# Attention moved between the router slots and the expert pairs, its results added beside the pairs, and the last segments routed singly

**Profiler page.** The page is one execution under the profiler, slowest core; times in us unless marked ns, Lnnn a source line. Parts: engine busy times, 40 slices in busy tenths (PEclk is TensorE's granted clock), DMA queues, the critical chain, the costliest instruction groups (busy, mean ns, idle before and its releaser), DMA issues.

```text
span 393.2 us, 9669 instructions
## 1 busy us (share of the span) xinstructions
PE 310.0 (79%) x2803; PEld 225.1 (57%) x2803; DVE 234.0 (60%) x1066; ACT 243.3 (62%) x837; POOL 181.3 (46%) x244
## 2 busy tenths in 40 slices
PE   0576789868872969999999999999999999998200
PEld 0454577646651647676766666676767676765100
DVE  4667888898947444666655666656466665555100
ACT  3337687889870356768677667676676767777000
POOL 4540344665567601454444445444545444455520
PEclk9989676998986679999999999999999999999855
DMA  6999931222222334666555555655556555540094
GB/s 185 351 358 318 270 96 66 99 84 82 76 95 102 110 102 124 189 180 182 163 145 159 155 159 165 180 155 167 162 155 190 148 156 169 152 117 0 2 143 71
DMA packets 59073, 58.82 MB, mean 150 GB/s; under 512 B 9498, under 2 KB 54663, under 8 KB 59020
## 3 DMA queue, kind: packets, MB, share of 16 engines
q1 hardware_dynamic: 49260, 39.19, 35.5%
q0 software_dynamic: 9760, 19.00, 15.7%
HBM read 34.93 MB, written 27.41 MB: 159 GB/s over the span
## 4 chain that ended last, share of the span: by engine, by line
PE 48%; DVE 17%; ACT 15%; issue 11%; POOL 2%; DMA 2%; SPq 0%; DVEq 0%; POOLq 0%; ACTq 0%
PE S L981 8%; DVE probs L606 5%; PE S L989 5%; PE B L959 4%; ACT probsT L773 4%; PE B L1002 4%; ACT probs L764 4%; PE B L1014 4%; PE Y L939 4%; ACT xn L716 4%; PE X L924 3%; PE B L962 3%; PE X L914 3%; PE X L850 2%; DVE st L435 2%
## 5 line engine op out<-in xcount | busy, mean ns | idle before, releaser
L412 POOL DMA_INDIRECT out<-xin,sidx x96 | 94.4, 983 | 119.1 <-DVE xin L582 98.6
L764 ACT ACTIVATE probs<-probs,nmax 128x128 f32<-128x128 f32 x256 | 100.1, 395 | 36.2 <-DVE nmax L606 36.1
L396 POOL DMA_INDIRECT rows<-xin,pos_i x64 | 62.0, 968 | 57.6 <-DVE pos_i L510 40.5
L606 DVE CUSTOM_DVE_ANT_0 probs<-S,causal 128x128 f32<-128x128 f32 x256 | 58.5, 284 | 27.7 <-PE S L981 27.5
L739 ACT ACTIVATE xT<-X 128x512 f32<-128x512 f32 x48 | 28.7, 597 | 37.7 <-PE X L914 37.6
L764 ACT ACTIVATION_READ_ACCUMULATOR probs<-probs,nmax 128x1 f32 x256 | 49.2, 192 | 0.0
L981 PE MATMUL S<-kblk,qT 32*128 32x256 f32 x256 | 37.5, 411 | 12.2 <-ACT qT L753 12.0
L989 PE MATMUL S<-ident,probs 128*128 128x128 f32 x256 | 44.9, 302 | 0.9 <-ACT probs L764 0.9
L989 PEld LDWEIGHTS S<-ident,probs 128*128 128x128 f32 x256 | 30.1, 151 | 18.0 <-issue 15.9
L773 ACT ACTIVATE probsT<-S 128x512 f32<-128x512 f32 x64 | 37.4, 584 | 2.1 <-PE S L989 2.0
L573 DVE TENSOR_SCALAR xin<-xin 128x256 f32<-128x256 f32 x96 | 36.1, 417 | 0.0
(11 more groups left out here) (146 smaller groups left out, 519.3 us busy)
## 6 DMA issues: line engine op xcount, KB each, us to landing
xin<-rows SPq DMA_DIRECT2D x96, 129.5 KB, 2.4
xin<-in_w SPq DMA_DIRECT2D x192, 64.0 KB
xin<-in_x SPq DMA_DIRECT2D x16, 512.0 KB, 8.7
rows<-pad SPq DMA_DIRECT2D x2, 2072.0 KB, 21.0
out<-att POOLq DMA_DIRECT2D x1, 1920.0 KB, 14.4
out<-xin,sidx POOLq DMA_INDIRECT x96, 3.0
rows<-xin,pos_i POOLq DMA_INDIRECT x64, 2.6
w_in_s<-in_w_in SPq DMA_DIRECT2D x1, 768.0 KB, 4.8
```

Source lines behind the costliest of these rows:

```text
L396: pool.indirect_dma_start(out=rows[:, :], out_offset=bass.IndirectOffsetOnAxis(ap=pos_i[:, n:n + 1], axis=0), in_=xin[:, k, r, :], in_offs ...
L412: pool.indirect_dma_start(out=out_rows[:, :], out_offset=bass.IndirectOffsetOnAxis(ap=sidx[:, s, t:t + 1], axis=0), in_=yb[:, s, t, :], in ...
L606: last = dve.tensor_tensor_reduce(probs[:, 4 * j + m, :], S[j][:, m * P:(m + 1) * P], causal[:, :], 1.0, HIGH, ALU.add, ALU.min, nmax[:, h ...
L764: last = act.activation(probs[:, 4 * j + m, :], probs[:, 4 * j + m, :], ACT.Exp, scale=-1.0, bias=nmax[:, h:h + 1], accum_out=psum[:, i % ...
```

**Old kernel.**

- time, median of three runs: 393.56 us
- the profiled execution: time, span: 395.02 us, 393.2 us
- mean granted TensorE clock: 0.91
- busy: TensorE (matmul), ScalarE, VectorE, GpSimd: 79%, 62%, 60%, 46%
- chain that ended last: TensorE, VectorE, ScalarE, issue: 48%, 17%, 15%, 11%
- DMA read and written: 34.93 MB, 27.41 MB

**Reference program.**

```
xn = _layernorm(x)
# attention: xi = xn.reshape(b, s, 512, c)[:, :, 0::4, :]
scores = einsum('bsqhd,bskhd->bshqk', q, k) / sqrt(16)      # causal mask, softmax p
o = einsum('bshqk,bskhd->bsqhd', p, v);  oi = einsum('bsmc,oc->bsmo', o, w_out) + b_out
# experts
routed_idx = argmax(xn @ router_w.T + router_b)
h = relu(xn @ w1[e] + b1[e]);  y = relu(h @ w2[e] + b2[e])   # e = routed_idx of the token
out = x + attention(xn) + experts(xn)
```

**Change tried.** Quarters: slots 1 to 4 take two each (slot 1 three, with -1 and 0), slots 5 to 15 one, quarter 19 stands beside the last segment's ranks, the pairs take 20 to 67, and nothing stands between tables and pairs or behind the pairs. Adds: attention's results are added in six pieces, issued by GpSimd behind the scatters of pairs 30, 32, 34, 39, 44 and 46. So that no scatter of a token that attention adds to can come behind its add, the attended tokens of an expert are placed below a middle row and the others above it, and their tiles come first; the tables get twice the columns (two parts for each expert), and every ranking has two counts and one base for each of the four tokens of a row. The rows' padding is written between the loads of segments 4 and 5, ahead of the first row scatter, and its two pieces now stand at both ends of the upper part. Routing: segments 12 to 15 are routed and ranked one at a time instead of in twos, and from the batch that ends with segment 7 on, ranks and places follow in the slot of the routing instead of the one behind. The reciprocal roots keep their old grouping (`ROOTS`). The first pair's weights are loaded ahead of its rows.

```diff
-SHARE = NTOK + 2 * P
+LOW = NTOK // R
+MID = LOW * (R - 1) + 2 * P
+SHARE = 2 * LOW + MID
...
-BATCHES = [(0,), (1,)] + [(k, k + 1) for k in range(2, NSEG, 2)]
+ROOTS = [(0,), (1,)] + [(k, k + 1) for k in range(2, NSEG, 2)]
+BATCHES = [(0,), (1,)] + [(k, k + 1) for k in range(2, 12, 2)] + [(k,) for k in range(12, NSEG)]
+
+SOON = 8
+EARLY = 10
 assert NTILE >= T + E - 1
 
 
 
 
-QUARTERS = {s: [s - 2] for s in range(1, NSEG)}
-GAP = list(range(14, 18))
-QUARTERS.update({NSEG + n: [18 + n] for n in range(NPAIR)})
-TAIL = [66, 67]
+QUARTERS = {s: [s + 3] for s in range(5, NSEG)}
+QUARTERS.update({1: [-1, 0, 1], 2: [2, 3], 3: [4, 5], 4: [6, 7]})
+LAST_RANKS = 19
+QUARTERS.update({NSEG + n: [20 + n] for n in range(NPAIR)})
+ADDED_AT = {30: (0, 4), 32: (4, 8), 34: (8, 11), 39: (11, 14), 44: (14, 15), 46: (15, 16)}
+assert min(ADDED_AT) >= (LOW // P + E - 1 + 1) // 2 + NB
...
+        def late_ranks(s):
+            return ends_at[s - 2] if s - 2 in ends_at and 2 < s and s - 1 < SOON else None
+
+        def soon_ranks(s):
+            return ends_at[s - 1] if s - 1 in ends_at and s >= SOON else None
...
+            load_x(4)
+            sp.wait_ge(pool_set, POOL_PAD)
+            for fill in (rows_share[:, LOW:LOW + P, :], rows_share[:, LOW + MID - P:LOW + MID, :]):
+                sp.dma_start(fill.rearrange("g p c -> p g c"), pad[:, None, :].broadcast_to([P, E // 2, ROW]))\
+                    .then_inc(pads_out, 16)
+            for k in range(5, NSEG):
                 load_x(k)
 
-            sp.wait_ge(pool_set, POOL_ALL)
-            for guard in (rows_share[:, 0:P, :], rows_share[:, SHARE - P:SHARE, :]):
-                sp.dma_start(guard.rearrange("g p c -> p g c"), pad[:, None, :].broadcast_to([P, E // 2, ROW]))\
-                    .then_inc(pads_out, 16)
...
+                if n == 0:
+                    for u in range(4):
+                        sp.wait_ge(rows_early[u], 16 * EARLY)
+                    weights(n)
+                    for u in range(4):
+                        sp.wait_ge(rows_out[u], 16 * (NSEG - EARLY))
...
+            pool.wait_ge(pads_out, 32)
...
+            def add(i0, i1):
+                pool.wait_ge(att_done, i1)
+                pool.dma_start(att_rows[:, i0:i1, :], att[:, i0:i1, :], accum_op=ALU.add).then_inc(added, 16)
...
+                if n in ADDED_AT:
+                    add(*ADDED_AT[n])
+
             for s in range(NB):
                 pool.wait_ge(scattered[s], 32 * (NPAIR // NB))
-            pool.wait_ge(att_done, NSEG - 1)
-            pool.dma_start(att_rows[:, 0:NSEG - 1, :], att[:, 0:NSEG - 1, :], accum_op=ALU.add).then_inc(added, 16)
-            pool.wait_ge(att_done, NSEG)
-            pool.dma_start(att_rows[:, NSEG - 1:NSEG, :], att[:, NSEG - 1:NSEG, :], accum_op=ALU.add)\
-                .then_inc(added, 16)
-            pool.wait_ge(added, 32)
+            pool.wait_ge(added, 16 * len(ADDED_AT))
...
-                with nc.allow_low_precision(reason="counts of at most 64, which bf16 holds exactly"):
-                    dve.reduce_sum(oh[:, 1 - u, 0, :], oh[:, u, 0:n + 1, :].rearrange("p t e -> p e t"), AX.X)\
+                behind = R * len(BATCHES[b + 1]) + 1 if b + 1 < len(BATCHES) else 1
+                with nc.allow_low_precision(reason="counts of at most 48, which bf16 holds exactly"):
+                    dve.reduce_sum(oh[:, 1 - u, 0, :], oh[:, u, 0:ns + 1, :].rearrange("p t e -> p e t"), AX.X)
+                    dve.reduce_sum(oh[:, 1 - u, behind, :], oh[:, u, ns + 1:n + 2, :].rearrange("p t e -> p e t"), AX.X)\
                         .then_inc(acc_done, 1)
...
+            def quarter(a):
+                drain(a)
+                soften(a)
...
-                for a in quarters:
-                    drain(a)
-                    soften(a)
-                if s + 1 in begins_at:
-                    newton(begins_at[s + 1])
+                if s == 1:
+                    dve.wait_ge(pool_set, POOL_ALL)
+                for a in quarters[:1]:
+                    quarter(a)
+                if late_ranks(s) is not None:
+                    place(late_ranks(s))
+                if s + 1 in roots_at:
+                    newton(roots_at[s + 1])
                 if s + 1 < NSEG:
                     normalise1(s + 1)
-                if s == 1:
-                    dve.wait_ge(pool_set, POOL_ALL)
-                    dve.wait_ge(bias_psum, 1)
-                    dve.tensor_copy(b_eff[:, :], B[:, 0:D]).then_inc(bias_done, 1)
                 if s == 0:
                     dve.wait_ge(pool_set, POOL_ROUTER)
                     route(0)
+                    stats(2)
+                if s == 1:
                     place(0)
-                    stats(2)
-                if s >= 3 and s - 2 in ends_at:
-                    place(ends_at[s - 2])
+                if s == 2:
+                    dve.wait_ge(bias_psum, 1)
+                    dve.tensor_copy(b_eff[:, :], B[:, 0:D]).then_inc(bias_done, 1)
                 if s >= 2 and s - 1 in ends_at:
                     route(ends_at[s - 1])
                 if s + 3 < NSEG:
                     stats(s + 3)
+                if soon_ranks(s) is not None:
+                    place(soon_ranks(s))
+                for a in quarters[1:]:
+                    quarter(a)
             route(len(BATCHES) - 1)
+            quarter(LAST_RANKS)
             place(len(BATCHES) - 1)
             metadata()
-            for a in GAP:
-                drain(a)
-                soften(a)
             normalise2(0)
             for n in range(NPAIR):
-                quarters = QUARTERS.get(NSEG + n, [])
-                for a in quarters:
-                    drain(a)
-                    soften(a)
+                quarter(QUARTERS[NSEG + n][0])
                 if n + 1 < NPAIR:
                     normalise2(n + 1)
                 if n >= 1:
                     sums(n - 1)
             sums(NPAIR - 1)
-            for a in TAIL:
-                drain(a)
-                soften(a)
...
-                for a in quarters:
+                for a in quarters[:1]:
                     soften(a, 1)
-            for a in GAP:
-                soften(a, 0)
-                turn(a)
-                soften(a, 1)
+                for a in quarters[1:]:
+                    quarter(a)
+            quarter(LAST_RANKS)
             act.wait_ge(b1_done, 1)
             for n in range(NPAIR):
-                quarters = QUARTERS.get(NSEG + n, [])
+                a = QUARTERS[NSEG + n][0]
                 turn_x2(n)
-                for a in quarters:
-                    soften(a, 0)
-                    turn(a)
+                turn(a)
+                soften(a, 0)
+                begin(a)
                 hidden(n)
-                for a in quarters:
-                    soften(a, 1)
-            for a in TAIL:
-                soften(a, 0)
-                turn(a)
                 soften(a, 1)
...
+                ns = n // R
                 pe.matmul(to, before[:, :], oh[:, u, 1:n + 1, :].rearrange("p t e -> p (t e)"), start=True, stop=False)
-                pe.matmul(to.rearrange("p (t e) -> p t e", e=E), onesb[0:3, :],
-                          ebase_b[:, None, :].broadcast_to([3, n, E]), start=False, stop=False)
-                for t in range(n):
-                    last = pe.matmul(to[:, t * E:].rearrange("p (t e) -> p t e", e=E), onesb[:, :],
-                                     oh[:, u, t:t + 1, :].broadcast_to([P, n - t, E]), start=False, stop=t == n - 1)
+                pe.matmul(to.rearrange("p (r s e) -> p r s e", r=R, e=E), onesb[0:3, :],
+                          ebase_b[:, :, None, :].broadcast_to([3, R, ns, E]), start=False, stop=False)
+
+                def count(slot, t0, t1, stop=False):
+                    return pe.matmul(to[:, t0 * E:t1 * E].rearrange("p (t e) -> p t e", e=E), onesb[:, :],
+                                     oh[:, u, slot:slot + 1, :].broadcast_to([P, t1 - t0, E]), start=False, stop=stop)
+
+                for t in range(ns):
+                    count(t, t, ns)
+                count(n + 1, ns, n)
+                for t in range(ns + 1, n):
+                    last = count(t, t, n, stop=t == n - 1)
                 last.then_inc(rank_psum, 1)
...
+                if late_ranks(s) is not None:
+                    ranks(late_ranks(s))
+                if s == 1:
+                    pe.wait_ge(pool_set, POOL_ROUTER)
+                    ranks(0)
                 if s >= 2 and s - 1 in ends_at:
                     logits_back(s - 1)
-                if s == 1:
+                if s == 2:
                     biases()
-                for a in quarters:
+                for a in quarters[:1]:
                     turn(a)
+                    begin(a)
                 logits(s)
-                for a in quarters:
+                for a in quarters[:1]:
                     step_on(a)
-                if s == 0:
-                    logits_back(0)
```

(113 more changed lines are left out.)

132 lines of the change are left out of this document (73 added, 59 removed).

**After the run.** The edit saved 3.6% of the run time.

| | before | after |
|---|---|---|
| time, median | 393.94 us (four runs) | 379.52 us (377.48 to 380.53, four runs) |
| ratio | 1 | 0.9637, 95% interval 0.9581 to 0.9693 |
| profiled execution: time, span | 395.02 us, 393.2 us | 380.53 us, 378.7 us |
| mean granted TensorE clock | 0.91 | 0.919 |

The account below looks back on a forecast made before the run. The prediction took TensorE to bound the pairs, TensorE and ScalarE mixed the router slots, and attention's adds the end. Its terms, -22.5 + 1 - 14 - 2.5 - 1 + 22 - 5 + 3, gave about -19: 373 us, range 363 to 384.

Parts of the forecast that it names:

- That a pair keeps its pace whatever is reordered in it: Beside the pairs: TensorE is busy 38.34 of 40 us at full clock, so reordering inside a pair gains nothing.
- the emptier quarters of the last pairs: At the last pairs: they carry emptier quarters of attention, which takes off 2.5 us.
- That the adds, put beside the pairs, take 22.5 us from the end and give back about 1: After the last scatter lands: 22.5 us gone, about 1 us given back for issuing the last add ahead of the last scatters.
- That four quarters fill the stretch behind the tables, and 12 us are left without them: Last positions to first pair, 26 us: without the four quarters and with four scatters instead of eight, 14 us gone.
- That six more quarters ahead of the tables cost 22 us, 5 of them in waits that are there anyway: Router slots: 3.7 us a quarter, 22 us, 5 of it in slot 1's waits; first pair at nearly its old time.
- That the padding, written earlier, delays loads that nobody waits for yet: Segment loads: pads written earlier delay only loads not yet waited for; no cost was put in the sum.
- The way to end slower that was named: Doubled slots wait serially at lower clock, adds hold up pairs' buffers: 22 us and more eaten, near 400 us; slower 0.04.
- The sum: Whole kernel: -22.5 + 1 - 14 - 2.5 - 1 + 22 - 5 + 3, about -19 us; 373 us predicted.
- That the gain would be chiefly the end: Whole kernel: with the first pair at nearly its old time, most of the gain comes from the end.

**Why the sum was near and its terms were not.**

**The main cause.** Two parts made the kernel faster and one made it slower: the adds of attention beside the pairs, a new order inside each pair (it stands in the diff: the probabilities are transposed ahead of the pair's outputs, and copied ahead of the next exponentials), and the quarters doubled in the router slots. With the adds of attention put behind the pairs again the changed kernel took 392.98 us instead of 379.52: their place beside the pairs is worth 13.5 us (by the traces 13.8 us, from the last sums to the end). With only the order inside a pair put back it took 392.0 us: the order is worth 12.5 us. (By the ratios to the kernel before on the same chip, 0.9973 and 0.9905 against 0.9637, it is 13.2 and 10.6 us.) Against these the first pair begins 11.9 us later (159.41 instead of 147.53 us). Most of that is the place of the quarters: with one quarter a slot, five of them behind the tables and the padding behind the load of segment 7, the first pair began at 151.4 us and the kernel took 370.62 us; with the same padding and the doubled slots it began at 159.3 us and took 380.54 us.

**That a pair keeps its pace whatever is reordered in it: wrong, and the largest miss.** It was argued from TensorE being busy 38.34 of 40 us at full clock. From the first pair to the last sums the time fell by 14.8 us, where 2.5 us were forecast. Of this 11.8 us come back when the order is put back (215.2 instead of 203.4 us), and 10.9 us with TensorE's order alone (one run). The other 3.0 us are near the 2.5 forecast for the emptier quarters of the last pairs. A pair with the queries, in TensorE's timeline, first before and then after:

```profile
211.14 0.60 PE L914 MATMUL X<-ident,xin 128*128 128x128 f32 x4
211.58 0.38 PE L934 MATMUL Y<-b_b,selb 96*128 96x256 bf16 x2
211.89 0.70 PE L939 MATMUL Y<-xin,hT 64*128 64x256 f32 x4
212.53 0.66 PE L989 MATMUL S<-ident,probs 128*128 128x128 f32 x4
213.02 1.06 PE L970 MATMUL B<-xTa,w_in_s 128*128 128x128 f32 x8
214.01 0.66 PE L924 MATMUL X<-xT,xin 128*64 128x128 f32 x8
215.35 1.13 PE L981 MATMUL S<-kblk,qT 32*128 32x256 f32 x8 [0.68 <-ACT qT L753]
```

```profile
211.86 0.60 PE L979 MATMUL X<-ident,xin 128*128 128x128 f32 x4
212.30 0.60 PE L1055 MATMUL S<-ident,probs 128*128 128x128 f32 x4
212.74 0.38 PE L999 MATMUL Y<-b_b,selb 96*128 96x256 bf16 x2
213.05 0.70 PE L1004 MATMUL Y<-xin,hT 64*128 64x256 f32 x4
213.68 1.16 PE L1036 MATMUL B<-xTa,w_in_s 128*128 128x128 f32 x8
214.77 0.66 PE L989 MATMUL X<-xT,xin 128*64 128x128 f32 x8
215.58 1.13 PE L1047 MATMUL S<-kblk,qT 32*128 32x256 f32 x8 [0.15 <-ACT qT L806]
```

The transposes of the probabilities now stand right behind those of the pair, so ScalarE copies them 1.1 us behind the pair's first transpose instead of 3.1 and comes to the queries sooner: the wait for `qT`, their copy, falls from 0.68 to 0.15 us in one pair of four. In two other pairs of four the gain is 0.15 us, since the four transposes of the probabilities hold TensorE 0.44 us, start to next start, between transposes and the bias matmuls, and 0.58 us between the outputs and the hidden layer (0.49 us in the rows shown); in the pair with the attention sum it is 0.32 us, since there TensorE also waited for the copied probabilities (the sum began 0.76 us behind the start of the matmuls ahead of it, and 0.59 us after the change). That makes 1.10 us in four pairs, 18.34 to 17.24. A "busy" TensorE had room: over sixteen pairs its idle time fell from 3.1 to 0.6 us, and its busy time for the same matmuls from 70.25 to 68.32 us.

**That the adds, put beside the pairs, take 22.5 us from the end and give back about 1: right in mechanism, too large.** The time from the last sums to the end fell by 11.6 us. The 22.5 us ran from the landing of the last scatter to the end of the span and counted what the changed kernel has at its end too. After the change the span ends 7.0 us behind the issue of the last scatter (378.7 - 371.75) with no add behind it; in the kernel before that issue ended at 369.59 us, so without adds it would have ended near 376.6 (an estimate from these two traces), and the adds were worth 16.6 us. Of that 5.1 us were given back, not 1: GpSimd issues the last scatter 8.9 us behind the last sums, where it was 3.9 us. With the adds behind the pairs it was 6.5 us, so 2.4 us of it are the adds in GpSimd's queue; the rest comes with the emptier last pairs, whose last sums VectorE makes 1.9 and 1.8 us apart (3.2 and 3.6 before), while GpSimd needs 3.4 us for the scatters of a pair. The new order isn't the reason: with it put back, the last scatter was issued 8.8 us behind the last sums. That the emptier pairs are is read from the timelines, and no run changed them alone.

**That four quarters fill the stretch behind the tables, and 12 us are left without them: nearly.** 15.8 us were left, 9.9 us less than before. The forecast waited for four scatters behind the last positions. The trace shows eight back to back from 143.91 us on, then a landing of 2.8 and a load of 2.2 us before the first pair at 159.41: GpSimd has not paused since 123.73 us, when the eight scatters of segments 10 and 11 began, and is 4 us behind when the positions of segment 14 come; those of 15 come 3.9 us later, and it needs 5.1 us for four scatters. With the last segments routed in twos 18.3 us were left, so single routing is worth 2.5 us there; what it costs ahead of the positions is less than one execution differs from another, and the times show no difference (382.84 against 379.52 us, overlapping intervals).

**That six more quarters ahead of the tables cost 22 us, 5 of them in waits that are there anyway, and leave the first pair at nearly its old time: the size of the first stage was near, the price of a quarter and the conclusion wrong.** The last positions come 19 to 22 us later by the traces (forecast 19), but the first pair 11.9 us, where the forecast's terms make 5. With the padding moved, five quarters ahead of the tables cost 22.3 us (143.05 against 120.73 us to the last positions), 4.5 us each where 3.7 were forecast; behind the tables the same five take 14.4 us (30.7 against 16.3 us to the first pair), 2.9 us each. The move cost 8 us in these stages and 9.9 us in the times. Slots 1 to 4 in the changed kernel, and then about the same slots with one quarter a slot and the padding later, where they begin at 17.1, 25.4, 31.5 and 37.1 us and end at 43.9 (windows: us, busy us of TensorE, its weight loads, VectorE, ScalarE, GpSimd, granted clock, DMA share, GB/s):

```profile
16.60:32.10 15.50, 11.07 (x59) 8.47 (x59) 9.07 (x41) 4.16 (x11) 0.00 (x0) 0.84 1.10 266
32.10:47.90 15.80, 13.07 (x61) 9.70 (x60) 6.82 (x41) 8.71 (x32) 4.21 (x4) 0.51 1.08 337
47.90:59.00 11.10, 8.33 (x91) 6.24 (x90) 7.77 (x46) 7.98 (x28) 3.84 (x4) 0.79 0.47 155
59.00:71.60 12.60, 9.52 (x59) 7.73 (x58) 6.17 (x26) 7.21 (x25) 0.00 (x0) 0.77 0.01 1
```

```profile
17.00:26.00 9.00, 7.24 (x47) 5.88 (x48) 7.58 (x34) 3.57 (x10) 0.03 (x1) 1.00 1.06 327
26.00:31.00 5.00, 3.48 (x38) 2.41 (x36) 4.68 (x20) 3.11 (x8) 0.00 (x0) 1.00 1.10 284
31.00:37.00 6.00, 3.94 (x37) 2.61 (x37) 4.98 (x27) 4.46 (x14) 0.00 (x0) 1.00 1.10 231
37.00:46.00 9.00, 6.94 (x46) 5.58 (x46) 6.82 (x37) 5.80 (x21) 5.18 (x6) 0.70 1.09 361
```

In the doubled slots no engine is full, and TensorE, the busiest, runs much of the time at the lower of its two clocks, 1.2 GHz of 2.4 (0.51 is nearly all of slot 2). But most of a quarter's price is not the clock: with doubled slots and the padding later, slots 1 and 2 took 28.2 us at a granted clock of 1.00 and 0.93, and with one quarter a slot 14.4 us at 1.00. Between them lie 13.8 us for three more quarters and the biases (2.7 us of TensorE's time), so about 3.7 us a quarter at nearly full clock. In that doubled slot 2 TensorE stood still for 2.73 us until ScalarE had the exponentials (`probs`). How much the lower clock of the other slots adds stays open.

**That the padding, written earlier, delays loads that nobody waits for yet: right for the changed kernel only.** There the padding's place made no difference that the times show (380.54 against 379.52 us). With one quarter a slot, and the padding where the change puts it, VectorE is ready for segment 5 sooner than its load lands, waits 7.7 us for it, and the time was 378.41 us: this wait hid nearly the whole gain of the faster slots. With the padding moved the time was 370.62 us.

**The way to end slower that was named: one half came, the other not.** The doubled slots do wait serially between engines, and the lower clock is there. But the adds in the scatters' queue held no pair up: four pairs took 17.24 us with the adds beside them and without.

**The sum.** 379.52 us lies in the forecast range, 363 to 384. The terms make -19 us, which is 374.6 and not the 373 us that was named. The spans show -14.5, near it by luck, since the errors had opposite signs: the pairs gave 12 us more than forecast, the end 10 us less, the stretch behind the tables 4 us less, and the slots cost 3 us more (0 to 3 by the other executions). That the gain would be chiefly the end missed too: the pairs gave 14.8 us and the end 11.6.

**What to carry to other kernels.**

A stage whose busiest engine shows 96% can still be made faster by its order: look at the distance from start to start of neighbouring instructions and at what each hand-over to another engine waits for. Work taken off the end is worth the difference to a kernel that ends without it, not the whole stretch behind the last transfer, and the engine that gets the work into its queue may be the one that ends last. When undoing a part changes nothing, look for a new wait in that run before calling the part worthless.

**What was not expected of the hardware.**

A load's place in its queue counted for more than its size. The padding's two DMAs of 2072 KB stood ahead of the load of segment 5, which took 20.7 us to land with the quarter plan of the kernel before and 19.6 us with one quarter a slot; the median of the 16 loads was 8.7 us in the kernel before, where the padding stood behind all of them. The Trainium skill, DMA: Bandwidth & Descriptors, "Queues, rings and completion order", says that a DMA engine takes the descriptors of a ring in order; the traces agree, since the load landed 1.4 us behind the second piece of the padding, and moving it ahead of the padding took away the wait (slot 3 fell from 12.2 to 5.6 us with one quarter a slot).

The granted clock of one and the same slot differs between executions: slot 2 with its two quarters took 15.8 us at a mean clock of 0.51 in the changed kernel's profiled execution, and 12.7 to 12.8 us at 0.77, 0.93 and 0.92 in those with the pairs' order put back, with the adds behind the pairs and with the padding moved. With TensorE's order alone put back it took 15.8 us at 0.51 again, and with routing in twos 12.0 us at 0.81. The slot's work is the same in all of them, and slot 1 ahead of it took 14.9 to 15.6 us in each. So the two long ones are those at the lower of the two clocks nearly throughout, but the others don't follow the mean clock; 3 us of a single profile's early stage can differ so, and the medians are what the verdicts rest on. The Trainium skill, TensorE: Matmul & The Clock Gate, "What's actually happening", says that how many matmuls run at the lower clock varies between runs of one kernel; these rows agree, and so do the four executions of the changed kernel, with mean clocks of 0.914 to 0.932.
